# Eight-core hybrid layer, grouped attention: VectorE's minima of the maxima one step sooner, and unread TensorE products among the first scores

## Chip, cores and metric

One Trainium2 chip, all 8 cores, one launch. The time is the device time of the slowest core in microseconds; the kernel before has a median of 455.29 us over 3 runs (454.49 to 455.34).

## The reference, cut to what matters

The input x is 1024 tokens x 512. The layer adds to x, one after the other: a convolution with causal block attention, a mixture of 64 experts of rank 16, grouped attention over all tokens, and the experts again. The change touches the grouped attention alone:

```python
q = (x @ q_w.T + q_b)   # 32 heads of 16
k = (x @ k_w.T + k_b)   # 8 heads of 16, each used by 4 query heads
v = (x @ v_w.T + v_b)
attn = softermax(q @ (k / 4).T)      # exp2(s - max(s)) / sum
out = (attn @ v) @ o_w.T + o_b
```

## The kernel before, in words

Each core holds all 1024 tokens with its own block of 128 first, computes the first three parts for what it needs, and in the grouped attention treats its own 128 queries (32 heads, that is 8 groups of 4) against all 1024 keys. The phases are convolution, block attention, experts, grouped attention (`phase_gqa`) and the tail for the own block (`phase_own_tail`: output projection, experts, result).

Each group n of `phase_gqa` goes through this:

- **Scores** (`score(m)`, L1349): for a query head j and a half h of the keys, a 128 x 512 tile of scores in one of 3 PSUM banks (`S_ps`, RING = 3). They serve only to find each row's maximum. The operands use 64 rows of the array. 64 of them, in the order of the list `scores`; the first 8 use the first half of the keys only, since the second half is projected late.
- **Maxima** (`maximum(m)`, L1540) on VectorE, one per score. `score(m)` waits for `maximum(m - 3)`.
- When the last of a group's maxima is there (`ended[n]` counts the scores up to it): `both_halves(n)` (L1548, L1549) takes the minimum of the two halves' negated maxima, once in fp32 and once rounded; `low_part(n)` (L1553) is the rest that rounding left.
- `turn_maxima(n)` (L1360) turns these on TensorE at step `max_step(n) = ended[n] + 3`, and ScalarE's `max_row_out(n)` (L1466, four instructions) writes them as extra rows of the query operand. From group 3 on, `turn_maxima` waits as well for VectorE's `sums` of an earlier group (L1560), as both use one PSUM bank.
- **Key scores** (`key_scores(e)`, L1369) are the scores once more, keys on partitions, with the maxima subtracted by those extra rows; 64 of them, 8 for each group, in 3 banks (`E_ps`). ScalarE takes the exponentials (L1509), `key_scores(e)` waits for that of e - 3.
- **Mixes** (`mix`, L1381): after each four exponentials, four column tiles at once multiply them with the values; then `mixed_out` (L1474), `turn_mix` (L1393) and on VectorE `sums`, `invert`, `normalise`.

The order is written out by hand: one loop over t in each engine's stream, with score m = t + 8 at step t, and key score e = t - 9 (LEAD = 9). So for t from 0 to 8 TensorE has no key scores: the steps hold a score and, at t = 0, 1, 3, 5, 6 (`PICK_AT`), the preparation of a part of the key operand (`pick_keys`, L1337, two instructions of 128 rows), at t = 1 also the turning of the values (L1316), at t = 7 `turn_maxima(0)`. `key_scores(0)` waits for `max_row_out(0)`. The helper `keep_running(pe, core, bank, n)` (L36) multiplies the identity with itself n times (fp32, 128 x 128, two matmul records each) into a bank nobody reads; the kernel has such calls where TensorE waits, none among the scores.

VectorE's loop has after `maximum(m)` of each step: `low_part(n)` if m is one past `ended[n]`, `both_halves(n)` if m is `ended[n]`, then `sums`, `invert`, `normalise` where they are due.

Of the kernel before, what the change touches and what calls it, by code (L numbers as in the profile page):

```python
# [30 lines left out]
def keep_running(pe, core, bank, n):  # L31

    for _ in range(n):
        pe.matmul(bank[:, 0:P], core.ident[:, :], core.ident[:, :], start=True, stop=True, skip_group_check=True)  # L36
# [1109 lines left out]
def op_rows(g):  # L1146
    return slice(ROWS * (g % 2), ROWS * (g % 2) + ROWS)
# [9 lines left out]
def phase_gqa(core, scope, b, d, loaded, first_xT):  # L1157
# [24 lines left out]
    E_ps, turn_ps = bank_b[0:3], bank_b[3]  # L1182
# [20 lines left out]
    LEAD, PICK_AT = 9, (0, 1, 3, 5, 6)  # L1203
# [34 lines left out]
    with nc.Block() as block:  # L1238
# [43 lines left out]
        def _(pe):  # L1282
# [9 lines left out]
            def project(u, between=((),) * 4, at_third=None):  # L1292

                w, h = units[u]
                if h:
                    pe.wait_ge(ln.lo_ready, 4)
                pe.wait_ge(w_lo_ready, w + 1)
                if u >= 2:

                    pe.wait_ge(*((lo_ready, 1) if w == K else (hi_ready, 2)))  # L1300
                for k in range(dk):
                    last = parts_matmul(pe, out_ps[u % 2][:, :], (w_hi[:, w, k, :], w_lo[:, w, k, :]),
                                        columns(k, h), start=(k == 0), stop=(k == dk - 1))
                    for m in between[k]:
                        score(m)
                    if k == 2 and at_third is not None:
                        at_third()
                last.then_inc(projected, 1)

            def turn_values(h):  # L1310
                pe.wait_ge(hi_ready, 2 * h + 2)
                if h:
                    pe.wait_ge(v_ready, h)
                for i in range(4):
                    t = slice((4 * h + i) * P, (4 * h + i + 1) * P)
                    last = pe.transpose(v_ps[:, i * P:(i + 1) * P], vT[:, t], core.ident[:, :])  # L1316
                last.then_inc(v_turned, 1)
# [14 lines left out]
            def pick_keys(i):  # L1332
                h, p = KEY_PICKS[i]
                pe.wait_ge(lo_ready, h + 1)
                pe.wait_ge(op_ready, 4 + i - 1)
                for part, k in enumerate((kT_hi, kT_lo)):
                    last = pe.matmul(pick_ps[4 + i][:, :], pick[:, 1, p, part, :], k[:, tokens(h)],  # L1337
                                     start=(part == 0), stop=(part == 1))
                last.then_inc(picked, 1)

            def score(m):
                g, j, h = scores[m]
                if m == 0:
                    pe.wait_ge(ln.lo_ready, 4)
                if j == 0:
                    pe.wait_ge(op_ready, 4 + KEY_PICKS.index((h, g // 2)) + 1)
                if m >= RING:
                    pe.wait_ge(part_ready, m - RING + 1)
                pe.matmul(S_ps[m % RING][:, :], q_op[op_rows(g), j, g // 2, :],  # L1349
                          k_op[op_rows(g), g // 2, tokens(h)], start=True, stop=True).then_inc(scored, 1)  # L1350

            def turn_maxima(n):
                if n == 0:
                    pe.wait_ge(v_ready, 2)
                pe.wait_ge(max_ready, n + 1)
                if n >= 1:
                    pe.wait_ge(max_row_ready, n)
                if mixes_before(n) > 0:
                    pe.wait_ge(sum_ready, mixes_before(n))
                pe.matmul(turn_ps[max_rows(n), 0:P], max_parts[:, n % 2, :, :].bitcast(F32).rearrange("p r j -> p (r j)"),  # L1360
                          core.ident[:, :], start=True, stop=True, skip_group_check=True).then_inc(max_turned, 1)

            def key_scores(e):
                g, u = e // UNITS, e % UNITS
                if u == 0:
                    pe.wait_ge(max_row_ready, g + 1)
                if e >= RING:
                    pe.wait_ge(exp_ready, e - RING + 1)
                pe.matmul(E_ps[e % RING][:, :].rearrange("p (j t) -> p j t", t=P),  # L1369
                          k_op[op_rows(g), g // 2, u * P:(u + 1) * P], q_op[op_rows(g), :, g // 2, :],  # L1370
                          start=True, stop=True).then_inc(keyed, 1)

            def mix(quad):
                n, second = quad // 2, quad % 2
                if quad == 0:
                    pe.wait_ge(v_ready, 2)
                pe.wait_ge(exp_ready, QUAD * (quad + 1))
                if n >= 1 and not second:
                    pe.wait_ge(mixT_ready, n)
                for i in range(QUAD):  # L1380
                    last = pe.matmul(mix_ps[32 * i:32 * i + 32, :], values[:, QUAD * second + i, n, :],  # L1381
                                     prob[:, (QUAD * quad + i) % SLOTS, :], start=not second, stop=bool(second),
                                     skip_group_check=True)
                last.then_inc(mixed, 1)

            def turn_mix(n):
                pe.wait_ge(mixT_ready, n + 1)

                pe.wait_ge(max_row_ready, maxima_before(n))
                if n >= 1:  # L1390
                    pe.wait_ge(sum_ready, n)
                for j in range(PER):
                    last = pe.transpose(turn_ps[:, j * P:(j + 1) * P], mixT[:, j * P:(j + 1) * P], core.ident[:, :])  # L1393
                last.then_inc(mix_turned, 1)
# [18 lines left out]
            score(3)  # L1413
            project(3, ((4,), (5,), (), ()), lambda: pick_keys(2))
            score(6)
            score(7)
            for t in range(EXPS + LEAD):
                m = t + FIRST
                if m < len(scores):
                    score(m)  # L1420
                if t in PICK_AT:
                    pick_keys(3 + PICK_AT.index(t))
                if t == 1:
                    turn_values(1)
                for n in range(GROUPS):
                    if m == max_step(n):
                        turn_maxima(n)
                e = t - LEAD
                if e == 0:
                    pe.wait_ge(op_ready, 12)  # L1430
                if e >= 0:
                    key_scores(e)
                    if mix_after(e) >= 0:
                        mix(mix_after(e))
                    if turn_after(e) >= 0:
                        turn_mix(turn_after(e))
# [78 lines left out]
        def _(dve):  # L1515
# [9 lines left out]
            def unit(u):  # L1525
                w, h = units[u]
                if w == V:
                    dve.wait_ge(v_turned, h + 1)
                    dve.tensor_copy(values[:, 4 * h:4 * h + 4, :, 0:DH],
                                    v_ps[:, :].rearrange("p (i g e) -> p i g e", i=4, g=GROUPS)).then_inc(v_ready, 1)  # L1530
                    return
                dve.wait_ge(hi_ready, u + 1)
                dve.scalar_tensor_tensor(out=kT_lo[:, tokens(h)], in0=out_ps[u % 2][:, :], scalar=bias(K),
                                         in1=kT_hi[:, tokens(h)].bitcast(F32), op0=ALU.add, op1=ALU.subtract)\
                   .then_inc(lo_ready, 1)

            def maximum(m):
                g, j, h = scores[m]
                dve.wait_ge(scored, m + 1)
                dve.tensor_reduce(neg_part[:, g, j, h:h + 1], S_ps[m % RING][:, :], AX_X, ALU.max, negate=True)\  # L1540
                   .then_inc(part_ready, 1)
# [41 lines left out]
            for t in range(EXPS + LEAD + 4):  # L1583
                m = t + FIRST
                if m < len(scores):
                    maximum(m)
                if t == 1:
                    unit(3)
                for step, lag in ((low_part, 1), (both_halves, 0)):
                    for n in range(GROUPS):  # L1590
                        if m == ended[n] + lag:
                            step(n)
                for lag, step in enumerate((sums, invert, normalise)):
                    e = t - LEAD - lag - 1
                    if 0 <= e < EXPS and turn_after(e) >= 0:
                        step(turn_after(e))
# [228 lines left out]
```

## Time and profile before

| | us |
|---|---|
| median of 3 runs | 455.29 |
| profiled execution, its own time | 454.82 |
| its span, slowest core (core 3) | 453.0 |
| spans of the 8 cores | 438.8 to 453.0 |
| TensorE busy, core 3 | 411.2 (91%) |
| VectorE busy, core 3 | 250.9 (55%) |
| ScalarE busy, core 3 | 201.1 (44%) |

PE is TensorE's matmuls, PEld its weight loads, DVE is VectorE, ACT is ScalarE. Matmuls are pipelined: a record's length is not what it takes of the array, the distance between the starts of two records is. PEclk is the clock granted to TensorE as a share of full speed: 1.00 is 2.4 GHz, 0.50 is 1.2 GHz.

### The profile page before, as it was taken

To read this page: it belongs to the slowest core of one execution; us is meant where nothing else is said; L and a number is where in the kernel's file an instruction comes from. 1 tells how busy PE (TensorE), PEld (TensorE's weight loads), DVE (VectorE), ACT (ScalarE), POOL (GpSimd) and SP (SyncE) were. 2 spreads that over 40 slices of the span, in tenths; PEclk is the share of its full clock that TensorE was granted. 3 is DMA by queue.
4 is the path that set the end of the run, shared out by engine and by line. 5 is a ranking of instruction groups with operands and counts; after the bars stand their busy time and mean duration, and the time that the engine had idled before them with its cause. 6 is when DMAs were issued, how large, how long until landed. Compare 5 with 4: busy or idle time off the path is not lost. (4 is left out here: it accounts for less than half of the span.)

```text
span 453.0 us, 6235 instructions; the slowest of 8 cores (438.8 to 453.0 us)
## 1 busy us (share of the span) xinstructions
PE 411.2 (91%) x2170; PEld 286.9 (63%) x2170; DVE 250.9 (55%) x738; ACT 201.1 (44%) x545; POOL 106.4 (23%) x104
## 2 busy tenths in 40 slices
PE   0899999989999986687899999999999999999896
PEld 0588777756777665565688788877854444443552
DVE  3837313976666566459842544554957634771240
ACT  1611001078888775634622122332445745788220
POOL 0836403633333232209552000000800000000000
PEclk9999999999999999798999999999999655999999
DMA  7950001900000000004000000000300000000000
GB/s 202 312 163 0 0 1 31 325 29 1 2 1 2 1 2 1 0 3 139 0 0 1 1 2 0 0 1 0 117 1 0 1 0 0 2 0 0 1 1 23
DMA packets 9342, 15.51 MB, mean 34 GB/s; under 512 B 1104, under 2 KB 4688, under 8 KB 9312
## 3 DMA queue, kind: packets, MB, share of 16 engines
q1 hardware_dynamic: 8992, 14.56, 10.4%
q10 hardware_dynamic: 320, 0.56, 0.5%
q8 instruction: 17, 0.28, 0.2%
q14 instruction: 13, 0.11, 0.1%
HBM read 14.86 MB, written 0.26 MB: 33 GB/s over the span
## 5 line engine op out<-in xcount | busy, mean ns | idle before, releaser
L615 ACT ACTIVATE a_prob<-a_prob,a_neg_max 128x128 f32<-128x128 f32 x128 | 49.9, 392 | 36.1 <-DVE a_neg_max L680 36.1
L1540 DVE TENSOR_REDUCE g_neg_part<-bank 128x1 f32<-128x512 f32 x64 | 42.4, 686 | 27.3 <-PE bank L1349 27.1
L504 POOL TENSOR_TENSOR a_prob<-a_prob,a_row_inv 128x512 f32<-128x512 f32 x32 | 33.3, 1040 | 70.2 <-DVE a_row_inv L687 70.2
L1509 ACT ACTIVATE g_prob<-g_b 128x512 f32<-128x512 f32 x64 | 36.1, 603 | 19.1 <-PE g_b L1369 18.7
L978 ACT COPY f_h_sb<-f_up 128x512 f32<-128x512 f32 x16 | 9.4, 588 | 53.6 <-PE f_up L28 53.6
L1369 PE MATMUL g_b<-g_q_op,g_k_op 64*128 64x512 f32 x64 | 31.5, 507 | 1.8 <-ACT g_prob L1509 1.2
L1349 PE MATMUL bank<-g_k_op,g_q_op 64*128 64x512 f32 x64 | 31.5, 513 | 0.0
L26 PE MATMUL c_conv<-c_ln_xT_hi,conv_lo 128*128 128x512 f32 x72 | 29.9, 416 | 0.9 <-DVE c_ln_xT_lo L210 0.9
L680 DVE CUSTOM_DVE_ANT_0 a_prob<-bank,a_mask 128x128 f32<-128x128 f32 x128 | 29.2, 285 | 2.3 <-PE bank L532 2.3
L27 PE MATMUL c_conv<-c_ln_xT_lo,conv_hi 128*128 128x512 f32 x72 | 29.3, 407 | 0.0
L28 PE MATMUL c_conv<-c_ln_xT_hi,conv_hi 128*128 128x512 f32 x72 | 29.3, 407 | 0.0
L542 PE MATMUL a_T<-ident,a_prob 128*128 128x128 f32 x128 | 20.7, 286 | 7.0 <-ACT a_probT L623 6.2
L26 PE MATMUL bank<-f_b_hi,f_hg_lo 128*128 128x512 f32 x64 | 25.5, 399 | 0.5 <-DVE f_hg_lo L912 0.3
L1349 PEld LDWEIGHTS bank<-g_k_op,g_q_op 64*128 64x128 f32 x64 | 13.6, 221 | 19.3 <-issue 13.6
L28 PE MATMUL bank<-f_b_hi,f_hg_hi 128*128 128x512 f32 x64 | 25.3, 396 | 0.0
L27 PE MATMUL bank<-f_b_lo,f_hg_hi 128*128 128x512 f32 x64 | 25.3, 395 | 0.0
L542 PEld LDWEIGHTS a_T<-ident,a_prob 128*128 128x128 f32 x128 | 15.0, 145 | 15.6 <-issue 12.5
L615 ACT ACTIVATION_READ_ACCUMULATOR a_prob<-a_prob,a_neg_max 128x1 f32 x128 | 24.2, 189 | 0.0
L907 DVE TENSOR_TENSOR f_hg<-f_spread_ps,f_h_sb 128x512 f32<-128x512 f32 x16 | 11.0, 690 | 23.6 <-issue 15.3
L1369 PEld LDWEIGHTS g_b<-g_q_op,g_k_op 64*128 64x128 f32 x64 | 14.0, 223 | 12.5 <-ACT g_prob L1509 8.8
L1381 PE MATMUL bank<-g_prob,g_v 128*32 128x512 f32 x128 | 21.4, 747 | 0.2
L912 DVE TENSOR_TENSOR f_hg_lo<-f_hg,f_hg_hi 128x512 fp32r<-128x512 f32 x16 | 11.4, 711 | 17.5 <-ACT f_hg_hi L986 17.5
(296 smaller groups left out, 942.7 us busy)
## 6 DMA issues: line engine op xcount, KB each, us to landing
raw<-in_conv_w SPq DMA_DIRECT2D x3, 768.0 KB, 13.1
raw<-in_AT SPq DMA_DIRECT2D x1, 2048.0 KB, 11.8
raw<-in_Bm SPq DMA_DIRECT2D x1, 2048.0 KB, 16.7
x<-in_x SPq DMA_DIRECT2D x6, 256.0 KB, 13.4
gqa_raw<-in_qwT SPq DMA_DIRECT2D x1, 1024.0 KB, 5.6
b_ow<-in_owT SPq DMA_DIRECT2D x1, 1024.0 KB, 5.9
x<-in_x ACTq DMA_DIRECT2D x2, 256.0 KB, 6.1
raw<-in_wq SPq DMA_DIRECT2D x1, 512.0 KB, 11.3
```

The source lines that it names most:

```text
L26: pe.matmul(out, stationary[1], moving[0], start=start, stop=False)
L27: pe.matmul(out, stationary[0], moving[1], start=False, stop=False)
L28: return pe.matmul(out, stationary[0], moving[0], start=False, stop=stop)
L504: pool.tensor_tensor(p, p, bcast(row_inv[:, n, :], P), ALU.mult).then_inc(prob_ready, 1)
L542: last = pe.transpose(T_ps[:, t], prob[:, n % RING, t], core.ident[:, :])
L615: last = act.activation(p, p, ACT.Exp, bias=neg_max[:, n, j:j + 1], scale=-1.0, accum_out=row_sum[:, n, j:j + 1])
L680: last = dve.tensor_tensor_reduce(out=prob[:, n % RING, t], in0=S_ps[n % BANKS][:, t], in1=mask[:, :], scale=-1.0, scalar=3e38, op0=ALU.ad ...
L1349: pe.matmul(S_ps[m % RING][:, :], q_op[op_rows(g), j, g // 2, :], k_op[op_rows(g), g // 2, tokens(h)], start=True, stop=True).then_inc(sco ...
L1369: pe.matmul(E_ps[e % RING][:, :].rearrange("p (j t) -> p j t", t=P), k_op[op_rows(g), g // 2, u * P:(u + 1) * P], q_op[op_rows(g), :, g // ...
L1381: last = pe.matmul(mix_ps[32 * i:32 * i + 32, :], values[:, QUAD * second + i, n, :], prob[:, (QUAD * quad + i) % SLOTS, :], start=not sec ...
L1509: act.activation(prob[:, e % SLOTS, :], E_ps[e % RING][:, :], ACT.Exp, scale=SCALE).then_inc(exp_ready, 1)
L1540: dve.tensor_reduce(neg_part[:, g, j, h:h + 1], S_ps[m % RING][:, :], AX_X, ALU.max, negate=True)\
```

## The change

```diff
             score(6)
+            keep_running(pe, core, E_ps[0], 2)
             score(7)
             for t in range(EXPS + LEAD):
                 m = t + FIRST
                 if m < len(scores):
                     score(m)
+                if t < LEAD:
+
+                    keep_running(pe, core, E_ps[0], 1 if t in PICK_AT else 2)
                 if t in PICK_AT:
                     pick_keys(3 + PICK_AT.index(t))
...
-                for step, lag in ((low_part, 1), (both_halves, 0)):
+                for step, lag in ((low_part, 0), (both_halves, -1)):
                     for n in range(GROUPS):
                         if m == ended[n] + lag:
                             step(n)
```

The first hunk is in TensorE's stream: 2 products ahead of `score(7)`, then 1 product after the score in the five steps with a `pick_keys` and 2 in the other four (t = 2, 4, 7, 8); 15 products, 30 matmul records. At t = 7 they stand ahead of `turn_maxima(0)`. The bank `E_ps[0]` is free then; `key_scores(0)` overwrites it. The second hunk is in VectorE's stream: `both_halves(n)` comes right after the group's own last maximum, `low_part(n)` after one maximum more; each was one maximum later. Nothing that is read is computed differently.

## Rows read from the trace of the kernel before

**Rows 1.** Span and mean granted clock by core.

```profile
core 3: 453.0 us, clock 0.955
...
core 7: 438.8 us, clock 0.983
```

**Rows 2.** Core 3 by stretch: length, then PE, PEld, DVE, ACT, POOL busy, PEclk.

```profile
341.00:351.20 10.20, 9.58 (x35) 4.82 (x34) 8.07 (x19) 6.04 (x12) 0.00 (x0) 1.00 0.00 0
351.20:353.80 2.60, 2.58 (x11) 1.68 (x12) 2.37 (x6) 2.56 (x5) 0.00 (x0) 1.00 0.00 0
353.80:384.50 30.70, 30.01 (x91) 12.80 (x90) 14.44 (x30) 16.53 (x36) 0.00 (x0) 0.50 0.00 1
```

**Rows 3.** The same view: core 0's stretch at half clock, then core 7's.

```profile
350.60:371.10 20.50, 20.50 (x62) 9.42 (x61) 10.33 (x20) 12.14 (x26) 0.00 (x0) 0.50 0.00 1
...
348.80:355.70 6.90, 6.90 (x20) 3.42 (x21) 3.34 (x6) 4.57 (x12) 0.00 (x0) 0.51 0.01 2
```

**Rows 4.** Core 3, matmuls in order of time: start, length, instruction, [idle before, releaser].

```profile
348.45 0.50 PE L1337 MATMUL g_b<-g_kT_hi,g_pick 128*128 128x512 f32 x1
348.79 0.40 PE L1337 MATMUL g_b<-g_kT_lo,g_pick 128*128 128x512 f32 x1
349.12 0.49 PE L1349 MATMUL bank<-g_k_op,g_q_op 64*128 64x512 f32 x1
349.54 0.39 PE L1360 MATMUL g_b<-ident,g_max_parts 128*8 128x128 f32 x2
349.85 0.73 PE L1349 MATMUL bank<-g_k_op,g_q_op 64*128 64x512 f32 x2
351.22 0.47 PE L1369 MATMUL g_b<-g_q_op,g_k_op 64*128 64x512 f32 x1 [0.64 <-ACT g_q_op L1466]
...
355.30 0.79 PE L1369 MATMUL g_b<-g_q_op,g_k_op 64*128 64x512 f32 x1 [0.69 <-ACT g_prob L1509]
...
356.87 1.93 PE L1381 MATMUL bank<-g_prob,g_v 128*32 128x512 f32 x8
```

**Rows 5.** Core 3, line 36 in the tail: 12 products standing back to back.

```profile
L36 PE MATMUL t_xT_ps<-ident x24: 273/275/275, 428.6 to 431.2; 128*128 128x128 f32 x24
```

**Rows 6.** Per-line view, matmuls of lines 1369 and 1664: core 0, core 3, core 7; first and last start.

```profile
L1369 PE MATMUL g_b<-g_q_op,g_k_op x64: 385/478/793, 349.7 to 412.4; 64*128 64x512 f32 x64
L1664 PE MATMUL t_up<-raw,t_xT x16: 592/592/648, 427.6 to 434.1; 128*128 128x512 f32 x16
...
L1369 PE MATMUL g_b<-g_q_op,g_k_op x64: 386/493/792, 351.2 to 418.7; 64*128 64x512 f32 x64
L1664 PE MATMUL t_up<-raw,t_xT x16: 592/592/648, 433.9 to 440.4; 128*128 128x512 f32 x16
...
L1369 PE MATMUL g_b<-g_q_op,g_k_op x64: 385/393/792, 347.3 to 404.4; 64*128 64x512 f32 x64
L1664 PE MATMUL t_up<-raw,t_xT x16: 592/592/648, 419.7 to 426.2; 128*128 128x512 f32 x16
```

**Rows 7.** Core 3, ScalarE in order of time around the first key score.

```profile
349.96 1.12 ACT L1466 ACTIVATE g_q_op<-g_b,g_own_head 8x128 fp32r<-8x128 f32 x4
351.10 1.28 ACT L1509 ACT_TABLE_LOAD   x1
...
353.50 1.12 ACT L1466 ACTIVATE g_q_op<-g_b,g_own_head 8x128 fp32r<-8x128 f32 x4
354.65 2.07 ACT L1509 ACTIVATE g_prob<-g_b 128x512 f32<-128x512 f32 x4
```

**Rows 8.** Core 0 at full clock, in order of time, around the turning of group 4's maxima.

```profile
379.04 0.69 DVE L1540 TENSOR_REDUCE g_neg_part<-bank 128x1 f32<-128x512 f32 x1 [0.19 <-PE bank L1349]
...
379.65 0.15 DVE L1553 TENSOR_TENSOR g_max_parts<-g_neg_max,g_max_parts 128x4 fp32r<-128x4 f32 x1
379.72 0.44 DVE L1560 TENSOR_REDUCE g_total<-g_b 128x68 f32<-128x272 f32 x1
...
380.30 0.38 PE L1360 MATMUL g_b<-ident,g_max_parts 128*8 128x128 f32 x2 [0.36 <-DVE g_total L1560]
```

## The prediction, made before the changed kernel was run

> **What bounds the kernel now.** I read the spans and clocks of the cores first, then the granted clock by stretch, then TensorE's order of time around the first key score, and last what the other engines do there. The slowest core spans 453.0 us, the fastest 438.8, and they differ in mean clock [rows 1]. The stretches show where. Core 3 runs at 2.4 GHz up to 353.8 us, then at 1.2 GHz for 30.7 us, with TensorE busy for 30.01 of them [rows 2]. Core 0 is at 1.2 GHz for 20.5 us, core 7 for 6.9 us, and TensorE is busy throughout these too [rows 3]. So TensorE bounds this stage while its clock is halved.
>
> What that costs comes from the way between two fixed places of the program: the first key score (line 1369) and the first matmul of the tail's experts (line 1664) [rows 6]. It is 427.6 - 349.7 = 77.9 us on core 0, 433.9 - 351.2 = 82.7 on core 3, 419.7 - 347.3 = 72.4 on core 7. From core 7 to core 3 that is 10.3 us for 23.8 us more at 1.2 GHz: 0.43 us for each such microsecond (core 0, with 5.5 us for 13.6 us more, gives 0.40). With no halved clock the way would be 72.4 - 6.9 x 0.43 = 69.4 us.
>
> What TensorE did before the clock fell: it fell 1.5 us after the first key score on core 7, 0.9 us on core 0 and 2.6 us on core 3 (rows 3 and 2 against rows 6). Around that place it has scores and key scores of 64 rows, no mixes (the first is at 356.87), and waits: the one at 351.22 follows a score that started at 350.19 (the second of the pair at 349.85), held up by ScalarE's writing of the maxima's rows, and 355.30 waited for exponentials [rows 4]. TensorE looks 94% busy (9.58 of 10.20 us) in the 10 us before [rows 2], but that counts records' lengths; the array has less to do.
>
> **The change, part by part.**
>
> *A product.* 24 records start between 428.6 and 431.2 [rows 5]: 2.6 / 23 = 0.113 us each, 0.226 us a product, 3.4 us for 15. That is a rate under full clock with nothing between. The Trainium skill (TensorE: Matmul & The Clock Gate, Back-to-back issue gap) gives about 56 ns for an isolated matmul of 128 columns at full clock; by it 30 records would be an estimated 1.7 us, and the row, of twice that, decides.
>
> *Their changeovers.* TensorE's starts just before the first key score are 0.42 us apart from a score to an instruction of 128 rows (349.12 to 349.54) and 0.34 us from a score to a score (349.85, two in 0.73 us, the last 0.39 long). The pair at 349.54 takes 0.31 to the next score, so 0.20 from its second record on [rows 4]. A step "score, 2 products, score" is then 0.42 + 3 x 0.113 + 0.20 = 0.96 us against 0.34, 0.62 more. There are four: ahead of score 7 and at t = 2, 4, 8. At t = 7 `turn_maxima(0)` follows the score anyway, so there two products add 0.45. In the five steps with a key preparation the changeover is paid already: 0.226 each, 1.13. Sum 2.5 + 0.45 + 1.13 = 4.1 us.
>
> *What lies beside other work.* Little. In this stretch the starts follow each other at the changeovers' distances (0.34, 0.33, 0.42, 0.31) with no idle noted until 351.22 [rows 4], so TensorE bounds it and VectorE's maxima are a step behind. The scores' ring of three adds nothing: VectorE would wait longer for each score, which costs nothing. The two products of t = 8 fall partly into the wait for the maxima's rows: that wait is ScalarE's 1.12 us after `turn_maxima(0)` [rows 7], two scores (0.65 us) are inside it, and 0.62 us more just fit between 350.19 and 351.22. So of the sum 4.1 - 0.6 = 3.5 us is in front of key score 0. Bounds: 2.6 us (13 products at the bare rate less one changeover saved) and 4.1 us (nothing hidden). I take 3.5, since each term has its row. Everything behind is queued on it: the scores' maxima, the rows of the maxima on ScalarE, the table load of 1.28 us and the first exponentials, all 3.5 us later [rows 7]. The products' bank is read by nobody, so they add no wait on another engine. No DMA is moved.
>
> *VectorE's order.* For groups 3 to 7 `turn_maxima` was not released by `low_part` but by `sums`: low part at 379.65, sums at 379.72, turning at 380.30 after idle time ended by g_total [rows 8]. `low_part` moves to before the maximum at 379.04, where VectorE sat idle 0.19 us, so the sums can start 0.07 us earlier: 5 x 0.07 = 0.35 us. Groups 0 and 1 gain nothing, as TensorE comes to the turning later than VectorE is ready; group 2 has no sums to wait for and may gain up to one maximum, 0.6 us. `both_halves` now follows the maximum it needs at once and waits for its write: the same 0.07 to 0.1 us, in idle time. I take 0.4 us gained, ends -0.2 (a loss) and 1.0.
>
> *The clock.* The products put 3.4 us of full-row array work into the stage in which the scores' 64 rows and VectorE's pace leave the array poorly used. What the clock then does no row shows; the ends are the same stretches at 1.2 GHz as now, and none.
>
> **The forecast.** On the slowest core the clock falls not at all, or for one short stretch like core 7's. On core 3's times the first key score comes at 351.2 + 3.5 = 354.7; the way to line 1664 is 69.4 to 72.4, less 0.4; and 453.0 - 433.9 = 19.1 us are left [rows 1, 6]. The span is 442.8 to 445.8. Between the execution's own time, 454.82, and its span lie 1.8 us; the execution is 0.5 us below the median. Own time 444.6 to 447.6; for the median I say 447.5, since with eight cores the longest stretch counts. Chance 0.43. Own range with the bounds of the terms: 443 to 449.5.
>
> **Rivals.**
>
> *A. The clock falls all the same, later (slower).* The products end at t = 8. From key score 0 to the first mix there are 356.87 - 351.22 = 5.65 us with 64-row work alone and two waits, 1.0 us before and 0.69 us within [rows 4], set by ScalarE's two times 1.12 us and the table load [rows 7]. The change puts nothing there, and core 3 fell right inside it, 2.6 us after key score 0, although TensorE had no idle noted in the 2.6 us before (2.58 of 2.60 busy) [rows 2]. The Trainium skill (the same page, A second HAM failure mode: psum-queue depth-cycling) has the clock lowered by many short idle times between groups of matmuls that cycle through PSUM banks; by that the ring's waits behind key score 0 bring it down and the products are no cure, which core 3's row supports. If the slowest core then is at half clock for 30.7 us as core 3 is, the span is 453.0 + 3.5 - 0.4 = 456.1, the time 457.9, or 458.4 against the median. The point from which this decides: the added 3.1 us equal 3.1 / 0.43 = 7 us of half clock, so a slowest core with over 23.5 us of it is slower than before. For it: all three stretches read started behind the first key score. Against it: core 0's and core 7's fell soon enough behind it that work ahead of it may have decided. Chance 0.34 of slower, 456.2 to 459.
>
> *B. Later and shorter.* The same fall, but with core 0's 20.5 us as the longest: 354.7 + 77.9 - 0.4 + 19.1 = 451.3, time 453.1, some 453.6 for the median; with 10 to 15 us, 449 to 451. Chance 0.14, faster still.
>
> *C. Gain and loss cancel.* About 23 us at half clock on the slowest, or the clock as before and most products hidden: 454.4 to 456.2. It needs TensorE to have idle time among the scores, against rows 4. Chance 0.09.
>
> **How the numbers follow.** A measurement of this kernel can tell about 0.2%, 0.9 us, from no change. Faster: forecast 0.43 and rival B 0.14, 0.57. Same: 0.09. Slower: 0.34. Both signs hold much, so the whole range runs from 444 to 458.6, and the forecast's own is 443 to 449.5.
>
> **What would show it.** Right: the granted clock is 1.00 on every core from 340 to 400 us, or 0.50 for under 8 us; the first key score stands about 3.5 us later against the first score; line 36 has 30 records more, 0.11 us apart; `low_part` starts one maximum sooner and the sums 0.07 us sooner. Wrong: a stretch at 0.50 beginning 3 to 6 us after the first key score (rival A or B; its length on the slowest core says which), or a first key score less than 2.6 us later (the products were hidden).

## The result, and the profile after

The changed kernel has a median of 452.21 us over 20 runs, against 455.49 us over 20 runs of the kernel before; the ratio is 0.9886, with a 95% interval of 0.9853 to 0.9918. The profiled execution took 450.54 us. It is faster, by less than the number that was forecast. The ratios in this document are of fast runs alone, which for the changed kernel leaves out six of the 20, of 455.1 to 470.7 us.

The ratio flatters the change, for in each of those six one or two single cores are long, over 453 us at a mean clock of 0.927 to 0.965, and the others are as elsewhere; the longest has core 1 at 468.9 us. Nothing marks that as a disturbance from outside. Only spans and clocks are on record for them, so where the clock fell isn't shown. The two medians over all runs give 452.21 / 455.49 = 0.993, and the runs spread from 447.5 to 470.7 us, against 453.9 to 458.2 before.

The spans and clocks by core [rows 1 has two of before]:

```profile
core 0: 448.7 us, clock 0.972
core 1: 443.5 us, clock 0.987
core 2: 441.2 us, clock 0.988
core 3: 445.3 us, clock 0.987
core 4: 442.8 us, clock 0.978
core 5: 441.7 us, clock 0.982
core 6: 442.4 us, clock 0.989
core 7: 442.0 us, clock 0.978
```

Seven cores lie within 4.1 us; one stands 3.4 us above the next. Core 0 by stretch (length, then PE, PEld, DVE, ACT, POOL busy, and PEclk), split at its first key score, 353.8:

```profile
341.00:353.80 12.80, 12.80 (x59) 7.75 (x59) 8.72 (x18) 5.32 (x11) 0.00 (x0) 1.00 0.00 0
353.80:359.40 5.60, 4.59 (x24) 2.25 (x23) 4.58 (x9) 5.54 (x12) 0.00 (x0) 1.00 0.01 3
359.40:373.00 13.60, 13.60 (x44) 6.08 (x40) 6.47 (x15) 7.17 (x15) 0.00 (x0) 0.50 0.00 0
373.00:414.00 41.00, 39.19 (x206) 17.54 (x204) 24.82 (x63) 33.05 (x72) 0.00 (x0) 1.00 0.00 1
```

And core 1, which is like the other six:

```profile
341.00:354.50 13.50, 13.50 (x62) 8.04 (x60) 8.72 (x18) 6.02 (x12) 0.00 (x0) 1.00 0.00 0
354.50:409.00 54.50, 51.67 (x268) 23.46 (x267) 35.49 (x83) 45.62 (x99) 0.00 (x0) 1.00 0.00 1
```

Before, all eight cores fell to 1.2 GHz in this stage, each within 2.6 us of its first key score. Now seven hold 2.4 GHz through it, and core 0 falls 5.6 us behind its first key score, for 13.6 us. The way between the two fixed places [rows 6; what was line 1664 is line 1668 here], first core 0, then core 1:

```profile
L1369 PE MATMUL g_b<-g_q_op,g_k_op x64: 386/398/792, 353.8 to 414.4; 64*128 64x512 f32 x64
L1668 PE MATMUL t_up<-raw,t_xT x16: 592/592/648, 429.6 to 436.1; 128*128 128x512 f32 x16
...
L1369 PE MATMUL g_b<-g_q_op,g_k_op x64: 386/394/502, 354.5 to 409.1; 64*128 64x512 f32 x64
L1668 PE MATMUL t_up<-raw,t_xT x16: 592/592/648, 424.4 to 430.8; 128*128 128x512 f32 x16
```

It is 75.8 us on core 0 and 69.9 us on core 1. That is 5.9 us for 13.6 us at 1.2 GHz, 0.43 for each, the price that the prediction had worked out; and 69.9 against 72.4 to 82.7 before.

What was paid for it is read from the first score to the first key score. The first scores, of core 3 before and of core 1 now:

```profile
L1349 PE MATMUL bank<-g_k_op,g_q_op x64: 383/496/794, 333.0 to 404.9; 64*128 64x512 f32 x64
...
L1349 PE MATMUL bank<-g_k_op,g_q_op x64: 383/490/503, 332.0 to 395.4; 64*128 64x512 f32 x64
```

That is 351.2 - 333.0 = 18.2 us before and 354.5 - 332.0 = 22.5 now. Core 1's matmuls in order of time:

```profile
348.02 0.49 PE L1349 MATMUL bank<-g_k_op,g_q_op 64*128 64x512 f32 x1
348.44 0.71 PE L36 MATMUL g_b<-ident 128*128 128x128 f32 x4
349.08 0.50 PE L1349 MATMUL bank<-g_k_op,g_q_op 64*128 64x512 f32 x1
349.51 0.49 PE L36 MATMUL g_b<-ident 128*128 128x128 f32 x2
349.76 0.48 PE L1337 MATMUL bank<-g_kT_hi,g_pick 128*128 128x512 f32 x1
350.07 0.40 PE L1337 MATMUL bank<-g_kT_lo,g_pick 128*128 128x512 f32 x1
350.40 0.49 PE L1349 MATMUL bank<-g_k_op,g_q_op 64*128 64x512 f32 x1
...
351.70 0.50 PE L1349 MATMUL bank<-g_k_op,g_q_op 64*128 64x512 f32 x1
352.13 0.71 PE L36 MATMUL g_b<-ident 128*128 128x128 f32 x4
352.77 0.39 PE L1360 MATMUL g_b<-ident,g_max_parts 128*8 128x128 f32 x2
353.09 0.50 PE L1349 MATMUL bank<-g_k_op,g_q_op 64*128 64x512 f32 x1
353.52 0.71 PE L36 MATMUL g_b<-ident 128*128 128x128 f32 x4
354.16 0.49 PE L1349 MATMUL bank<-g_k_op,g_q_op 64*128 64x512 f32 x1
354.49 0.43 PE L1369 MATMUL g_b<-g_q_op,g_k_op 64*128 64x512 f32 x1
```

A step with two products takes 1.06 us from score to score (348.02 to 349.08) against 0.34 of before. A step with a key preparation takes 1.32 (349.08 to 350.40). The two products of t = 8 lie between the turning and the key score, 1.72 us apart now (352.77 to 354.49) and 1.68 before (349.54 to 351.22) [rows 4]: these are hidden, and the wait in front of the key score is gone. The second wait, 4.0 us behind it, is still there, 1.0 us long on all eight cores. Core 1:

```profile
358.52 0.50 PE L1369 MATMUL g_b<-g_q_op,g_k_op 64*128 64x512 f32 x1 [1.01 <-ACT g_prob L1513]
```

On core 0 the same wait ends at 357.79, and the clock falls 1.6 us later.

VectorE's new order at full clock, core 1, where the turning waits for the sums. First VectorE's rows, then TensorE's:

```profile
375.98 0.69 DVE L1544 TENSOR_REDUCE g_neg_part<-bank 128x1 f32<-128x512 f32 x1 [0.27 <-PE bank L1349]
376.59 0.43 DVE L1564 TENSOR_REDUCE g_total<-g_b 128x68 f32<-128x272 f32 x1
...
377.17 0.38 PE L1360 MATMUL g_b<-ident,g_max_parts 128*8 128x128 f32 x2 [0.28 <-DVE g_total L1564]
```

The sums follow the maximum directly: 0.61 us after it starts, against 379.72 - 379.04 = 0.68 [rows 8]. TensorE's idle time ahead of the turning is 0.28 instead of 0.36 us.

### The profile page after: what moved, and what is told of

Its sections match the earlier page's. It is cut to its first block and busy times, and to the rows that moved or that the text cites. A ratio compares the mean times of both kernels' runs of the same rounds, so it can differ in the third digit from the quotient of the medians.

```text
span 448.7 us, 6295 instructions; the slowest of 8 cores (441.2 to 448.7 us)
## 1 busy us (share of the span) xinstructions
PE 408.2 (91%) x2200; PEld 287.7 (64%) x2200; DVE 252.6 (56%) x738; ACT 200.7 (45%) x545; POOL 106.4 (24%) x104
## 5 line engine op out<-in xcount | busy, mean ns | idle before, releaser
L504 POOL TENSOR_TENSOR a_prob<-a_prob,a_row_inv 128x512 f32<-128x512 f32 x32 | 33.3, 1040 | 69.9 <-DVE a_row_inv L687 69.9
L1369 PE MATMUL g_b<-g_q_op,g_k_op 64*128 64x512 f32 x64 | 28.9, 466 | 1.5 <-ACT g_prob L1513 1.5
L1349 PE MATMUL bank<-g_k_op,g_q_op 64*128 64x512 f32 x64 | 30.0, 479 | 0.0
L1349 PEld LDWEIGHTS bank<-g_k_op,g_q_op 64*128 64x128 f32 x64 | 12.6, 202 | 17.3 <-issue 10.4
L553 PE MATMUL a_O<-a_probT,a_v 128*64 128x128 f32 x256 | 17.5, 278 | 3.3 <-DVE a_oT_lo L691 3.3
L1256 POOL TENSOR_TENSOR g_w_lo<-gqa_raw,g_w_hi 128x512 fp32r<-128x512 f32 x2 | 2.5, 1279 | 73.9 <-ACT g_w_hi L1482 73.9
```

Source lines behind the costliest of these rows:

```text
L504: pool.tensor_tensor(p, p, bcast(row_inv[:, n, :], P), ALU.mult).then_inc(prob_ready, 1)
L553: last = pe.matmul(O_ps[64 * head:64 * head + 64, t], V[:, 4 * half_of(w) + j, e:e + 64], probT[:, (2 * w + head) % RING, t], start=True, ...
```

## The experiments

Edits are against the kernel before or the changed kernel, as told. "Way ahead" is the time from the first score to the first key score, "way behind" that from the first key score to the first matmul of the tail's experts; both are taken from the first starts in the per-line view. The experiments ran on three chips, and each is compared with runs of the kernel before on its own chip. Before, they were 18.2 and 72.4 to 82.7 us; in the changed kernel 22.5 and 69.9 (75.8 on core 0).

**The products alone, the order alone.** The changed kernel with the order taken back, and the kernel before with the new order:

```diff
-                for step, lag in ((low_part, 0), (both_halves, -1)):
+                for step, lag in ((low_part, 1), (both_halves, 0)):
```

> The changed kernel's 15 products, with VectorE's order as it was before. Theory (the products do all of it, by the clock): the ratio to the kernel before is that of the change, 0.985 to 0.992; the first key score stands 22.5 us behind the first score, as in the changed kernel; six or more cores keep 1.00 from 340 to 405 us. Rival (the earlier maxima bring the key score sooner and so carry part): the time is 1 to 2 us above the changed kernel's.

> VectorE's order changed, no products. Theory: all eight cores fall to 0.50 within 3 us of the first key score, as before; the way from the first score to the first key score stays at 18.2 to 18.3 us; ratio 0.997 to 1.001. Rival (the order is worth about what was forecast, 0.4 us, or moves the fall): the first key score moves by over 0.1 us or some cores keep their clock, ratio under 0.997.

The products alone: six runs from 447.7 to 467.9 us, median 456.76 against 455.86 of the kernel before beside them; the ratio of 0.9866 (0.9735 to 0.9998) rests on two of the six, so no gain in time is shown here. The clock's part is shown: six cores held 2.4 GHz in the profile, and two fell 4.8 and 5.3 us behind their first key score, for 3.4 and 27.3 us. The order alone: ratio 0.9952 (0.9916 to 0.9989), all eight cores fell, for 10.2 to 34.1 us. Core 1 of the products alone, first key score and its counterpart of line 1664:

```profile
L1369 PE MATMUL g_b<-g_q_op,g_k_op x64: 385/393/502, 353.9 to 409.2; 64*128 64x512 f32 x64
L1668 PE MATMUL t_up<-raw,t_xT x16: 592/592/648, 424.5 to 430.9; 128*128 128x512 f32 x16
```

The way behind is 70.6 us, 0.7 more than with the order. So what the clock did in the changed kernel is the products' doing, and the order is worth 0.7 us where the clock holds. The rival's 1 to 2 us in the median can't be read from runs so far apart. About half of the 0.7 us is in group 2, which has no sums to wait for. With the old order TensorE waits 0.32 us for the low part (started at 361.74) in this row of the same core; with the new order there is no such wait:

```profile
361.95 0.39 PE L1360 MATMUL g_b<-ident,g_max_parts 128*8 128x128 f32 x2 [0.32 <-DVE g_max_parts L1557]
```

Core 2 of the order alone, the stretch after its first key score at 348.4:

```profile
348.40:382.50 34.10, 34.10 (x100) 15.74 (x101) 17.43 (x36) 19.17 (x39) 0.00 (x0) 0.50 0.00 0
```

The expectation of a ratio of 0.997 to 1.001 for the order alone was missed by little. How much of it is the order is seen on cores with a stretch of the same length: four cores of this run have 20.5 us at 1.2 GHz and a way behind of 77.6 to 77.7 us, six of the kernel before have 20.5 us and 77.9. That is 0.2 to 0.3 us for the order there.

**Three products more, in the second wait.** To the changed kernel:

```diff
                 if e == 0:
                     pe.wait_ge(op_ready, 12)
+                if e == 5:
+                    keep_running(pe, core, mix_ps, 3)
                 if e >= 0:
                     key_scores(e)
```

> The changed kernel with 3 more products ahead of key score 5, where TensorE waits 1.4 us for exponentials. Theory (what still falls in the changed kernel falls because the stretch between key score 0 and the first mix has only 64-row work): no core falls to 0.50 in the profile, the way from the first key score to line 1668's first matmul is 69.8 us on every core, the median is 444 to 448 us and the spread of the runs shrinks to 3 us. Rival (the fall of one core is decided ahead of the first key score, or is chance): one core in eight still has a stretch at 0.50, median within 1.5 us of the changed kernel's.

Median 446.27 us, ratio 0.9778 (0.9755 to 0.9801), the five runs between 445.5 and 447.0. No core fell in the profile. Core 1 from its first key score on:

```profile
356.10:411.00 54.90, 52.90 (x275) 24.39 (x274) 35.48 (x83) 46.03 (x99) 0.00 (x0) 1.00 0.00 1
```

The way ahead is 22.5, the way behind 69.8 to 69.9 us on all eight cores. The three products cost nothing, and what the changed kernel still lost is back. On the same chip the products alone had reached 467.9 us.

**Only the two waits filled.** The kernel before with the new order, and five products instead of fifteen:

```diff
                 if e == 0:
                     pe.wait_ge(op_ready, 12)
+                    keep_running(pe, core, E_ps[0], 2)
+                if e == 5:
+                    keep_running(pe, core, mix_ps, 3)
```

> The kernel before with VectorE's new order and only 5 products, put where TensorE waits anyway: 2 ahead of key score 0, 3 ahead of key score 5; none among the scores. Theory (the clock needs work in the two waits, and the 15 products' 4.3 us of delay are the price of putting them elsewhere): first score to first key score 18.2 to 18.6 us, no core at 0.50 for over 3.5 us, median 440 to 444 us, ratio 0.965 to 0.975. Rival (the stretch of scores ahead needs the full-row work as well): most cores fall to 0.50 as before, ratio 0.99 to 1.0.

Median 442.51 us, ratio 0.969 (0.9664 to 0.9716). Core 3, matmuls in order of time:

```profile
350.30 0.73 PE L1349 MATMUL bank<-g_k_op,g_q_op 64*128 64x512 f32 x2
350.96 0.71 PE L36 MATMUL g_b<-ident 128*128 128x128 f32 x4
351.61 0.49 PE L1369 MATMUL g_b<-g_q_op,g_k_op 64*128 64x512 f32 x1
...
354.31 0.39 PE L1349 MATMUL bank<-g_k_op,g_q_op 64*128 64x512 f32 x1
354.64 0.94 PE L36 MATMUL bank<-ident 128*128 128x128 f32 x6
355.74 0.50 PE L1369 MATMUL g_b<-g_q_op,g_k_op 64*128 64x512 f32 x1 [0.17 <-ACT g_prob L1512]
```

The products fill the waits that stood there [rows 4] and the key scores come when they came: the way ahead is 18.1 to 18.2 us, the way behind 69.9 to 70.0, and no core fell in the profile. The slowest core spans 440.7 us. Four of the six runs took 441.3 to 442.6 us, two 454.5 and 455.6. In one of these two all four cores of a die are long (447.9 to 452.7 us), in the other cores 0 and 1 alone (453.8 and 453.6 us, at a mean clock of 0.93). There is no trace of either, so it isn't shown that five products always hold the clock. In its profile and in the median this version beats both kernels; the 4.3 us that the fifteen products put in front of the first key score bought nothing that these five don't.

**One wait at a time.** The same kernel with only the first of the two calls, and with only the second.

> Of the five products of the kernel with both waits filled, only the 2 ahead of key score 0, with VectorE's new order. Theory (the two waits are two separate causes, and what is added ahead of key score 0 only keeps the clock up to and a little past it): first score to first key score stays at 18.2 us; falls to 0.50 no longer begin within 2.6 us of the first key score, but on some to most cores 3.8 to 5.7 us behind it, as core 0 of the changed kernel; median 446 to 454 us. Rival (the wait ahead of key score 0 alone is the cause, and the fall of core 0 in the changed kernel is chance): at most one core falls, median 441 to 446 us.

> Only the 3 products ahead of key score 5, with VectorE's new order. Theory: most cores still fall to 0.50 within 1 us of the first key score, as before, since that is decided ahead of it; the cores whose fall would begin over 1.5 us behind it keep their clock; ratio 0.985 to 1.0. Rival (the stretch behind the first key score is the only cause): no core falls, median about 442 us.

Both are slower than the kernel before: medians 467.34 and 467.42 us, ratios 1.026 (1.0189 to 1.0331) and 1.0272 (1.0185 to 1.0359). With the first wait filled, four of eight cores fell, 4.1 to 5.6 us behind the first key score, where theory had it; with the second filled, five fell, 0.1 to 2.4 us behind it. So filling one wait leaves falls at the other, and both must be filled. The expectation that filling the second wait would spare the cores that fall over 1.5 us behind was missed on one core (2.4 us). The expected times, up to 454 and 455.5 us, were missed by 13 and 12 us, as some stretches are longer than any of before. The kernel with the first wait filled falls where the changed kernel does and took 465.5 to 468.2 us in all five runs, where the changed kernel mostly took 447 to 454; so the changed kernel's other products, among the scores, seem to have made the later fall rarer or shorter. No run isolates them. Core 1 with the first wait filled, and core 2 with the second:

```profile
355.90:410.50 54.60, 54.60 (x164) 23.76 (x164) 25.99 (x57) 27.39 (x57) 0.00 (x0) 0.50 0.00 1
```

```profile
349.50:410.90 61.40, 61.40 (x182) 28.15 (x181) 29.86 (x63) 31.56 (x65) 0.00 (x0) 0.50 0.00 1
```

**The products doubled.** The changed kernel with 4 for 2 and 2 for 1 everywhere among the scores:

```diff
-            keep_running(pe, core, E_ps[0], 2)
+            keep_running(pe, core, E_ps[0], 4)
...
-                    keep_running(pe, core, E_ps[0], 1 if t in PICK_AT else 2)
+                    keep_running(pe, core, E_ps[0], 2 if t in PICK_AT else 4)
```

> The changed kernel with each group of products doubled: 30 products, at the same places. Theory (products among the scores cost their own array time, 0.226 us each, but for those in the wait ahead of key score 0, and do nothing for the stretch behind it): first score to first key score 25.3 to 26.0 us instead of 22.5, the way behind it unchanged, some core in some run still at 0.50 from 3.8 to 5.7 us behind the first key score, median 453 to 459 us. Rival (more products ahead hold the clock through the stretch behind): no core ever falls, all runs within 2 us of each other, median 449 to 450 us.

Median 455.15 us, ratio 0.993 (0.9887 to 0.9972). Core 0, first score and first key score:

```profile
L1349 PE MATMUL bank<-g_k_op,g_q_op x64: 383/490/503, 332.9 to 399.2; 64*128 64x512 f32 x64
L1369 PE MATMUL g_b<-g_q_op,g_k_op x64: 386/393/502, 358.7 to 412.9; 64*128 64x512 f32 x64
```

The way ahead is 25.8 us, 3.3 more for 15 products: 0.22 each. Core 1 of eight still fell, 3.5 us behind its first key score:

```profile
360.20:377.30 17.10, 17.02 (x52) 7.37 (x53) 7.83 (x17) 8.97 (x19) 0.00 (x0) 0.50 0.00 0
```

The ten runs lie between 451.0 and 470.8 us. More work ahead doesn't hold the clock through the stretch behind. Small misses: the fall began 0.3 us sooner than expected, and the way behind was 69.4 us, not 69.9.

**The same five products, of 64 rows.** The kernel with both waits filled, with `core.ident[0:64, :]` as both operands of these five products; and that kernel with 128 rows and the old order of VectorE. The first, against the kernel before and without the order's lines:

```diff
+def keep_half(pe, core, bank, n):
...
+        pe.matmul(bank[:, 0:P], core.ident[0:64, :], core.ident[0:64, :], start=True, stop=True, skip_group_check=True)
...
                 if e == 0:
                     pe.wait_ge(op_ready, 12)
+                    keep_half(pe, core, E_ps[0], 2)
+                if e == 5:
+                    keep_half(pe, core, mix_ps, 3)
```

> The kernel with both waits filled (2 products ahead of key score 0, 3 ahead of key score 5), the same five products, but of 64 rows of the identity instead of 128. Theory, as the prediction had it (64-row work leaves the array poorly used, so that products of 64 rows help less): the times of the instructions stay (first score to first key score 18.1 to 18.3 us), but cores fall to 0.50 again within 6 us of the first key score, median 446 to 467 us. Rival (any product in the waits does, since what counts is that TensorE isn't idle): all eight cores keep their clock, median 441 to 444 us.

> The kernel with both waits filled, with VectorE's order as it was before the change. Theory (the order is worth 0.7 us behind the first key score at full clock, as between the run with the products alone and the changed kernel): the way from the first key score to line 1668's counterpart is 70.6 us instead of 69.9 on the cores that keep their clock, median 442.5 to 444 us. Rival (the order also keeps the clock, since TensorE idles less before it turns the maxima): some cores fall, median over 446 us.

On the chip of these two some of the cores 4 to 7 ran at 0.81 for some 150 us ahead of this stage (cores 6 and 7 in the first profile, 4 to 7 in the second), and spans and clocks of the kernel before show them long as well. So the medians (463.91 and 452.42 us, with 463.87 for the kernel before there) say little, and stretches are read. With 64 rows, two of eight cores fell, both 4.4 us behind the first key score and for 54.6 us. Core 0, then core 1, which held:

```profile
355.20:409.80 54.60, 54.60 (x164) 23.78 (x165) 25.94 (x57) 27.38 (x57) 0.00 (x0) 0.50 0.00 1
```

```profile
348.70:403.00 54.30, 52.07 (x273) 24.24 (x273) 35.59 (x85) 45.43 (x98) 0.00 (x0) 1.00 0.00 1
```

In the run with 128 rows on another chip none of eight fell; here, with 128 rows and the old order, none of eight either, so it isn't the order that holds the clock. The spans of all runs agree: one of the cores 0 to 3 is over 453 us in six of the eight runs with 64 rows, and none of them is over 450.5 us in the nine with 128. So products of 64 rows don't do what those of 128 do. Why isn't settled. The way ahead was 18.1 us in both, but the smaller products are done sooner, and the second wait is filled less. Core 1 with 64 rows, then core 0 with 128:

```profile
352.83 0.49 PE L1375 MATMUL g_b<-g_q_op,g_k_op 64*128 64x512 f32 x1 [0.36 <-ACT g_prob L1518]
...
352.50 0.50 PE L1369 MATMUL g_b<-g_q_op,g_k_op 64*128 64x512 f32 x1 [0.17 <-ACT g_prob L1512]
```

TensorE's idle time there is 0.36 to 0.38 us on all eight cores with 64 rows and 0.17 to 0.18 with 128. So either the rows count or the 0.2 us do; more products of 64 rows, which would part the two, were not run. With the old order the way behind was 70.6 us against 69.9: 0.7 for the order once more.

## Why the prediction was right or wrong

**The direction** was right, and so was the mechanism up to the first wait: with the products no core fell within 3 us of its first key score, alone or with the order, and with the order alone all eight did. That work ahead of key score 0 would carry the clock through the stretch behind it was wrong: twice the products didn't hold it on every core, and five in the two waits held it on all eight in the profile.

**The longest stretch on the slowest core** is the step that missed. The forecast took none, or one like core 7's 6.9 us, and so 447.5 us. The profiled execution had none on seven cores and 13.6 us on the eighth, beginning 5.6 us behind the first key score, which the prediction had named as a sign of being wrong. The median of 452.21 us is outside the forecast's own range of 443 to 449.5; that it lies in the whole range, 444 to 458.6, says little, as that held both signs. What came is rival B, later and shorter, which gave 449 to 451 us for 10 to 15 us; the execution took 450.54, and the median lies between that and B's 453.6. The slowest of eight cores is measured, and it differs from run to run: four of the 20 runs are in the forecast's own range, ten between 449.5 and 453.8 us, and six over 455. The reason stood in the text as rival A's place: nothing is added between key score 0 and the first mix. With three products there all eight cores held, at 446.3 us and with runs 1.6 us apart. B deserved more than its 0.14.

**The delay ahead** was 22.5 - 18.2 = 4.3 us against 3.5, and over the upper bound of 4.1. Three terms of the sum were mis-sized. A step with two products is 1.06 to 1.07 us, score to score, and not 0.96, as the first record of a group takes 0.21 us and not 0.113. The two products ahead of `turn_maxima(0)` cost 0.65 us (352.77 - 351.70 = 1.07 against 0.42) and not 0.45. And three of the five steps with a key preparation cost 0.32 us more, not 0.226, as 349.08 to 350.40 does against 0.98 to 1.00 of before. That `turn_maxima(0)`'s wait would hide the two products of t = 8 was right: 1.72 against 1.68 us. The bare product was right too: 0.22 us each when doubled. The Trainium skill's isolated 56 ns (TensorE: Matmul & The Clock Gate, Back-to-back issue gap) would have made the 15 extra ones an estimated 1.7 us; the run shows 3.3.

**The way behind at full clock** was put at 69.4 less 0.4 and is 69.9 with the order, 70.6 without: 0.9 us too low. The line through the stretches of before doesn't hold down to none: core 7's 6.9 us cost 72.4 - 70.6 = 1.8 us (70.6 being the way at full clock with the old order), 0.26 for each, and the 13.6 us of the changed kernel 0.43 for each. That a fall beside the two waits costs less at its beginning would explain it, but wasn't tested.

**VectorE's order** was put at 0.4 us gained and is worth 0.7: the 0.07 us for each group with sums, as forecast, and 0.32 us in group 2, whose up to 0.6 had hardly been counted.

**Rival A** (slower) gave the right place of the fall, up to 5.7 us behind the first key score, and not its length in the median run. Its length is the risk all the same: with only one wait filled, the stretches reach 54.6 and 61.4 us and the kernel becomes 2.6 to 2.7% slower. Why they are so long there isn't known. The Trainium skill (TensorE: Matmul & The Clock Gate, A second HAM failure mode: psum-queue depth-cycling) has short idle times between groups of matmuls lower the clock; the runs that fill the waits agree. Core 3's row, in which the prediction saw support for it, is no support: TensorE was busy for 2.58 of the 2.60 us before the fall.

**Rival C** is out as far as hiding goes: nothing but the two products of t = 8 was hidden. Its other form, about 23 us at half clock on the slowest core, would give the 455.1 to 455.6 us of three of the 20 runs; they have no trace.

## What to carry to other kernels

Where the clock falls, look for every wait near it and fill them all, with products in the waits themselves: the five cost nothing there, while products among dense work cost their own time (0.22 us each). Products of 128 rows did it here and those of 64 did not. A fix that covers one of two places can be worse than none: with one wait filled fewer cores fell, but one of them for far longer, and the slowest core is what is measured. Judge by every core's clock in the stage, not by the profile's slowest core alone, and by all runs: one profile of a kernel whose clock is near falling shows one draw.

## What was not expected of the hardware

- A stretch at 1.2 GHz, once begun, lasted 6.8 to 30.7 us in the kernel before, and up to 54.6 or 61.4 us in three of the experiments, with matmul records covering nearly all of the time. What decides its length wasn't tested and stays open.
- A group of small products behind a score starts with a record that takes 0.21 us, twice the others' 0.11: the last of four records, 0.275 us long, ends with the group at 0.71 us, so it starts 0.435 us behind the first, and 0.435 - 2 x 0.113 = 0.21.
- The way between the same two places is the same to 0.1 us on every core that holds its clock (69.8 to 69.9 us in the changed kernel); what differs between cores on this way is the clock's.
- In the changed kernel's profile every core has 9.0 to 15.1 us at a granted clock of 0.81 from 82 to 83 us on, and cores 0 and 1 have 5.1 us of it at some 27 us and 3.5 us at 322 us; the profile of the kernel before has none. The first score stands at 329.8 to 333.9 us against 329.1 to 333.0 before, so this cost little, and what brings it on wasn't tested.
